# Keys and queries with their two rotated halves on alternate partitions: rotation by two DMAs, weights reordered on GpSimd

**Profiler page.** How to read it: one execution, slowest core, us unless ns; L and a number is a source line. 1 busy time by engine, 2 the same in 40 slices (tenths; PEclk the granted TensorE clock), 3 DMA queues, 4 the chain that set the end, 5 groups by cost and what they waited for, 6 DMA issues and landing times. The chain is left out here.

```text
span 254.5 us, 4762 instructions; the slowest of 8 cores (249.7 to 254.5 us)
## 1 busy us (share of the span) xinstructions
PE 232.0 (91%) x1756; PEld 151.8 (60%) x1756; DVE 193.0 (76%) x312; ACT 157.4 (62%) x196; POOL 122.4 (48%) x62
## 2 busy tenths in 40 slices
PE   7697799897999989995999999999999999999982
PEld 3253375442776656652857566664767676769871
DVE  5959698758797889755876949594979797977345
ACT  2669698967497739770677539574776192727111
POOL 8910299283650995069706980299219930000000
PEclk9979999997999999996788888888888888888885
DMA  4477566678879988998799888998998888787500
GB/s 124 121 166 178 142 161 141 155 176 201 207 174 229 186 205 203 219 218 200 163 222 199 204 196 178 214 193 205 213 219 190 188 185 194 161 188 177 144 3 21
DMA packets 26855, 44.94 MB, mean 177 GB/s; under 512 B 5840, under 2 KB 9296, under 8 KB 26192
## 3 DMA queue, kind: packets, MB, share of 16 engines
q1 hardware_dynamic: 25584, 42.90, 74.4%
q10 hardware_dynamic: 1248, 1.74, 2.6%
HBM read 3.59 MB, written 0.13 MB: 15 GB/s over the span
## 5 line engine op out<-in xcount | busy, mean ns | idle before, releaser
L648 DVE CUSTOM_DVE_ANT_0 prob_t<-sc_ps,toe_t 128x1024 f32<-128x1024 f32 x64 | 76.6, 1214 | 37.7 <-PE sc_ps L432 19.0
L878 ACT ACTIVATE prob_t<-prob_t,neg_max_t,neg_p_t 128x2048 f32<-128x2048 f32 x30 | 62.6, 2088 | 43.7 <-DVE neg_max_t L656 43.7
L432 PE MATMUL sc_ps<-raw_t 64*128 64x512 f32 x256 | 72.6, 689 | 8.7 <-DVE neg_max_h_t L648 6.9
L375 POOL TENSOR_TENSOR raw_t<-raw_t,rope_t_t 128x1152 f32<-128x1152 f32 x14 | 36.9, 2639 | 81.1 <-DMA rot_t<-raw_t 81.1
L670 DVE STREAM_TRANSPOSE prob_t<-prob_t 128x1024 f32<-128x1024 f32 (+1 forms) x46 | 70.4, 1555 | 4.3 <-ACT prob_t L878 4.3
L451 PEld LDWEIGHTS o_ps<-pM_t,v_t 128*64 128x64 f32 x1024 | 63.7, 151 | 13.9 <-issue 13.8
L451 PE MATMUL o_ps<-pM_t,v_t 128*64 128x128 f32 x1024 | 67.8, 298 | 1.3 <-DMA pM_t<-prob_t 1.2
L432 PEld LDWEIGHTS sc_ps<-raw_t 64*128 64x128 f32 x256 | 25.7, 207 | 32.6 <-issue 32.2
L396 PEld LDWEIGHTS g_ps<-wv_t,xM_t 128*128 128x128 f32 x256 | 34.4, 209 | 17.2 <-issue 15.9
L396 PE MATMUL g_ps<-wv_t,xM_t 128*128 128x128 f32 x256 | 37.3, 299 | 0.5 <-ACT wv_t L801 0.5
L379 POOL TENSOR_TENSOR raw_t<-raw_t,rot_t 128x1152 f32<-128x1152 f32 x14 | 37.0, 2640 | 1.1
(11 more groups left out here) (94 smaller groups left out, 119.6 us busy)
## 6 DMA issues: line engine op xcount, KB each, us to landing
pM_t<-prob_t SPq DMA_DIRECT2D x224, 128.0 KB, 2.4
rot_t<-raw_t SPq DMA_DIRECT2D x20, 288.0 KB, 4.5
rot_t<-raw_t SPq DMA_DIRECT2D x24, 144.0 KB, 2.5
pM_t<-prob_t SPq DMA_DIRECT2D x24, 64.0 KB, 2.1
xT_t<-xT ACTq DMA_DIRECT2D x4, 256.0 KB, 5.9
v_t<-wv SPq DMA_DIRECT2D x2, 256.0 KB, 4.1
wo_t<-wo SPq DMA_DIRECT2D x2, 256.0 KB, 4.0
pM_t<-prob_t ACTq DMA_DIRECT2D x8, 64.0 KB, 2.0
```

The costliest lines, as they stand in the source:

```text
L375: nc.gpsimd.tensor_tensor(r, r, half_of(cos_t, half), ALU.mult).then_inc(pool_step, 1)
L432: mm = nc.tensor.matmul(sc_ps[:, 2 * h + c], k[rows, qt, HALF:HK], k[rows, half, W * c:W * c + W], start=True, stop=True)
L648: vec.tensor_tensor_reduce(prob[u % 2][h][:, HALF * half:HALF * half + HALF], sc_ps[:, 2 * h:2 * h + 2].rearrange("p a b -> p (a b)"), toe ...
L878: sca.activation(to, scores, ACT.Exp, bias=neg_max[:, u % 2, h:h + 1], scale=neg_p[:, 2 * (u // 2) + h:2 * (u // 2) + h + 1], accum_out=ro ...
```

**Old kernel.**

- time, median of 3 (us): 256.57 (256.3 to 261.17)
- profiled execution: its time / span of its slowest core (us): 256.3 / 254.5
- span, core by core (us): 249.7 to 254.5
- TensorE matmul busy: 232.0 us, 91%
- VectorE busy: 193.0 us, 76%
- ScalarE busy: 157.4 us, 62%
- GpSimd busy: 122.4 us, 48%
- mean granted TensorE clock, core by core: 0.874 to 0.960
- DMA: 44.94 MB, 26855 packets, 177 GB/s
- copies into `rot`: 24 of 144 KB and 20 of 288 KB

**Reference program.**

```python
def _rope(t, c, s):
    d2 = t.shape[-1] // 2
    t1, t2 = (t[..., :d2], t[..., d2:])
    return jnp.concatenate([t1 * c - t2 * s, t1 * s + t2 * c], axis=-1)
...
qkv = (x @ qkv_w.T).reshape(Bb, Ss, 3, H, D)          # Ss = 2048, H = 16, D = 64
q, k, v = ...
ang = pos[:, None] * rope_freqs[None, :]
q, k = _rope(q, cos(ang), sin(ang)), _rope(k, cos(ang), sin(ang))
scores = jnp.einsum('bhqd,bhkd->bhqk', q, k) * SCALE
kb = -p * jnp.log1p(a * dist)                          # p, a: one number per head
attn = jax.nn.softmax(scores + kb[None], axis=-1)
out = jnp.einsum('bhqk,bhkd->bhqd', attn, v) @ out_w.T
x = _layernorm(x + out)
x = _layernorm(x + x @ sign(weight).T)
```

**Change tried.** The channels of a head are now laid so that channel f of the first half is on partition 2f and channel f of the second half on partition 2f+1. The rotation exchanges even with odd partitions: two DMAs of 64 partitions each, where there were four of 32. The columns of the key and query weights must come in that order. They now land in the third bias tile (`toe[2]`, not written before 39 us) and GpSimd copies them into `wk` and `wq` in the new order: first pair 0 (128 columns each), then pair 1, then pairs 2 to 7 (768 columns each). TensorE waits for these copies (`paired`) and no longer for the DMAs, and ScalarE's first write of the third bias tile waits for the last of them. The selectors get the same order. The counts for which the readers of `rot` wait are halved. All sizes of the matmuls and passes stay.

```diff
--- before.py
+++ after.py
@@ -144,6 +144,7 @@
+        wk_land, wq_land = toe[2][:, 0:H * D], toe[2][:, H * D:2 * H * D]
         mixed_first = pM[:, 1, 1].rearrange("p i n q -> p (i n q)")
@@ -160,7 +161,7 @@
         sel_done, xM_done = sem("sel_done"), sem("xM_done")
-        w1_in = sem("w1_in")
+        w1_in, paired = sem("w1_in"), sem("paired")
         warmed, tables_done, tables_act = (sem(n) for n in ("warmed", "tables_done", "tables_act"))
@@ -248,10 +249,8 @@
             queue.wait_ge(k_added, 2 * (pair - 1))
-            for r in range(4):
-                src = r ^ 1
-                queue.dma_start(rot[32 * r:32 * r + 32],
-                                raw[pair % K_RING][32 * src:32 * src + 32]).then_inc(rot_in[0], 16)
+            for x in range(2):
+                queue.dma_start(rot[x::2], raw[pair % K_RING][1 - x::2]).then_inc(rot_in[0], 16)
@@ -259,10 +258,8 @@
                 queue.wait_ge(k_added, half + 1)
-            for r in range(4):
-                src = r ^ 1
-                queue.dma_start(half_of(rot, half)[32 * r:32 * r + 32],
-                                half_of(raw[pair], half)[32 * src:32 * src + 32]).then_inc(rot_in[half], 16)
+            for x in range(2):
+                queue.dma_start(half_of(rot, half)[x::2], half_of(raw[pair], half)[1 - x::2]).then_inc(rot_in[half], 16)
@@ -274,12 +271,12 @@
             spread(far_c, "distances", 2, far_in)
-            sp.dma_start(wk[:, 0:P], a["wkT"][:, 0:P]).then_inc(wk0_in, 16)
-            sp.dma_start(wq[:, 0:P], a["wqT"][:, 0:P]).then_inc(wq0_in, 16)
+            sp.dma_start(wk_land[:, 0:P], a["wkT"][:, 0:P]).then_inc(wk0_in, 16)
+            sp.dma_start(wq_land[:, 0:P], a["wqT"][:, 0:P]).then_inc(wq0_in, 16)
             spread(p_all, "bias_p", H, p_in)
             spread(a_all, "bias_a", H, a_in)
-            sp.dma_start(wk[:, P:2 * P], a["wkT"][:, P:2 * P]).then_inc(w1_in, 16)
-            sp.dma_start(wq[:, P:2 * P], a["wqT"][:, P:2 * P]).then_inc(w1_in, 16)
+            sp.dma_start(wk_land[:, P:2 * P], a["wkT"][:, P:2 * P]).then_inc(w1_in, 16)
+            sp.dma_start(wq_land[:, P:2 * P], a["wqT"][:, P:2 * P]).then_inc(w1_in, 16)
             sp.dma_start(ident[:], a["ident"][:, :]).then_inc(ident_in, 16)
@@ -307,8 +304,8 @@
             rotate_half(sp, 0, 1)
-            sp.dma_start(wk[:, 2 * P:], a["wkT"][:, 2 * P:]).then_inc(wk_in, 16)
-            sp.dma_start(wq[:, 2 * P:], a["wqT"][:, 2 * P:]).then_inc(wk_in, 16)
+            sp.dma_start(wk_land[:, 2 * P:], a["wkT"][:, 2 * P:]).then_inc(wk_in, 16)
+            sp.dma_start(wq_land[:, 2 * P:], a["wqT"][:, 2 * P:]).then_inc(wk_in, 16)
             rotate_half(sp, 1, 0)
@@ -337,29 +334,39 @@
             nc.gpsimd.iota(dist[:], [[1, TOE]], 0, 1, allow_small_or_imprecise_dtypes=True).then_inc(counted, 1)
-            nc.gpsimd.iota(sel[:].rearrange("p (g w) -> p g w", g=4), [[0, 4], [1, 32]], 0, -1,
+            nc.gpsimd.iota(sel[:].rearrange("p (h f x) -> p h f x", h=2, x=2), [[0, 2], [1, 32], [0, 2]], 0, -1,
                            allow_small_or_imprecise_dtypes=True).then_inc(picked, 1)
             pool.wait_ge(picked, 5)
-            groups = (sel[:].rearrange("p (n g w) -> p n g w", n=2, g=2),
-                      sel_sin[:].rearrange("p (n g w) -> p n g w", n=2, g=2))
-            nc.gpsimd.tensor_scalar(groups[1][:, :, 0], groups[0][:, :, 0], -1.0, None, ALU.mult
-                                    ).then_inc(sel_done, 1)
-            nc.gpsimd.tensor_copy(groups[1][:, :, 1], groups[0][:, :, 1]).then_inc(sel_done, 1)
+
+            def pair_up(first, last, landed, count):
+
+                for to, land, on in ((wk, wk_land, landed[0]), (wq, wq_land, landed[-1])):
+                    pool.wait_ge(on, count)
+                    cut = slice(P * first, P * last)
+                    nc.gpsimd.tensor_copy(to[:, cut].rearrange("p (n f x) -> p n f x", x=2, f=32),
+                                          land[:, cut].rearrange("p (n x f) -> p n f x", x=2, f=32)
+                                          ).then_inc(paired, 1)
+
+            pair_up(0, 1, (wk0_in, wq0_in), 16)
+            nc.gpsimd.tensor_scalar(sel_sin[:, 0::2], sel[:, 0::2], -1.0, None, ALU.mult).then_inc(sel_done, 1)
+            nc.gpsimd.tensor_copy(sel_sin[:, 1::2], sel[:, 1::2]).then_inc(sel_done, 1)
             pool.wait_ge(p_in, 16)
             nc.gpsimd.tensor_scalar(a_all[:], a_all[:], 0.01, None, ALU.max).then_inc(params, 1)
+            pair_up(1, 2, (w1_in,), 32)
             for r in range(4):
                                       ).then_inc(xM_done, 1)
+            pair_up(2, NPAIR, (wk_in,), 32)
             steps = 0
@@ -368,10 +375,10 @@
                         wait_for_keys(pool, pair, (half,))
-                        pool.wait_ge(rot_in[half], 64 * (pair + 1))
+                        pool.wait_ge(rot_in[half], 32 * (pair + 1))
                     elif half == 0:
                         wait_for_keys(pool, pair, (0, 1))
-                        pool.wait_ge(rot_in[0], 64 * (pair + 1))
+                        pool.wait_ge(rot_in[0], 32 * (pair + 1))
                     nc.gpsimd.tensor_tensor(r, r, half_of(cos_t, half), ALU.mult).then_inc(pool_step, 1)
@@ -477,12 +484,12 @@
             mm.then_inc(warmed, 1)
-            pe.wait_ge(wk0_in, 16)
+            pe.wait_ge(paired, 1)
             for job in START:
                 else:
-                    pe.wait_ge(wq0_in, 16)
+                    pe.wait_ge(paired, 2)
                     pe.wait_ge(xqT_in, 16)
@@ -500,7 +507,7 @@
             pe.wait_ge(xT_in[3], 16)
-            pe.wait_ge(w1_in, 32)
+            pe.wait_ge(paired, 4)
             for job in SECOND:
@@ -520,7 +527,7 @@
             score(3)
-            pe.wait_ge(wk_in, 32)
+            pe.wait_ge(paired, 6)
             for job in GROUP_4:
@@ -622,7 +629,7 @@
             steps[dve_step] += 1
-            dve.wait_ge(rot_in[0], 64)
+            dve.wait_ge(rot_in[0], 32)
             chain(vec.tensor_tensor(t, t, half_of(sin_t, 0), ALU.mult), dve_step)
@@ -695,7 +702,7 @@
             vec.tensor_tensor(along, r, half_of(cos_t, 1), ALU.mult).then_inc(dve_step, 1)
-            dve.wait_ge(rot_in[1], 64)
+            dve.wait_ge(rot_in[1], 32)
             vec.tensor_tensor(t, t, half_of(sin_t, 1), ALU.mult).then_inc(dve_step, 1)
@@ -857,6 +864,8 @@
                     return
+                if n == 2:
+                    act.wait_ge(paired, 6)
                 if n >= TOE_RING:
```

**Predicted.** TensorE was taken to bound the steady loop. From 256.6 us, plus 0.6 us for weight reordering at the start, minus 0.7 us for regrouping that starts sooner, came 256.5 us, range 253.5 to 259.0 us.

**After the run.** The edit saved 5.6% of the run time.

| | before | after |
|---|---|---|
| time, median of 12 (us) | 257.12 | 242.49 |
| ratio, 95% interval | | 0.9439 (0.9396 to 0.9481) |
| profiled execution: time / span of its slowest core (us) | 256.3 / 254.5 | 243.88 / 242.1 |
| spans, core by core (us) | 249.7 to 254.5 | 236.5 to 242.1 |
| mean granted clock, core by core | 0.874 to 0.960 | 0.955 to 0.986 |

The range on record, 253.5 to 259.0 us, missed.

What follows compares the result with a forecast made beforehand.

Steps and rivals of the forecast that it cites:

- TensorE bounds the steady loop, and its matmuls are unchanged: Steady state, pairs 3 to 7: TensorE is busy 26.20 to 26.75 of 27 us, so it bounds; matmuls stay the same.
- the bytes stay and the DMA engines are 0.90 busy, so the copies gain nothing: Rotations in the steady loop: same bytes, DMA engines 0.90 busy; no gain in DMA time was counted.
- the term for the DMA time of a rotation: Rotation copies in the steady loop: bytes unchanged, so no saving entered the sum.
- a rotated half earlier gives nothing, as it is 5.7 us early: Pair 3's first half: GpSimd ends at 90.8 us, its score starts 5.7 us later; earlier keys gain nothing by themselves.
- two issues fewer free the queue, 0 to 2 us: SyncE's queue: two issues fewer save about 1.7 us per pair; regrouping starts sooner, 0.7 us likely for the whole loop.
- the weight reordering costs 0.6 us at the start: Before the first projection: GpSimd's copies move it to about 8.0 us; partly hidden, counted as 0.6 us.
- halved DMA rate by alternate partitions: Rotation DMAs at half rate delay regrouping, some 1.5 us per pair for five pairs: about 265 us; slower, chance 0.06.
- the clock of 0.81: Later steady window: TensorE's mean granted clock between its two levels, with 26.75 of 27 us busy.

**Why the prediction missed: a rotation's bytes stayed, but its DMA time halved.**

**The main cause.** The forecast was 256.5 us, no change; measured were 242.5 us, a ratio of 0.944. A copy between groups of neighbouring partitions in one half of the 128 ran at half the rate of one that touches partitions from all 128. The 9216-byte packets of a rotation, the copy of a pair's keys and queries from `raw` into `rot`, took 692 ns before and 353 ns after; 128 of them over 16 engines are 5.5 us and 2.8 us. The regrouping copies of a pair's two units (a unit is one pair and 128 queries), which stand behind it on the same queue, are 2048 packets of 2048 bytes at 147 ns, 18.8 us. Before, a pair thus asked the DMA engines for 24.3 us, and a pair can run in 12.2 + 11.8 = 24.0 us where nothing hinders it; after, it asks for 21.6 us. Before, the regrouping behind each rotation came late, VectorE waited for it (9.9 us on a core of mean clock 0.960), TensorE waited for VectorE, and TensorE's granted clock fell; after, on a core of mean clock 0.974, no such wait is left, and the time between the same two products fell from 121.4 to 108.1 us.

With four DMAs per rotation instead of two, but each spread over all 128 partitions, the kernel took 243.5 to 244.4 us; with four alternate-partition DMAs that stay inside one half it took 256.1 us, ratio 0.997 (0.992 to 1.002). With the layout and the four issues of before but half the bytes in each rotation from pair 3 on, one execution took 246.95 us. That the packet time is the cause rests on these runs; the chain from late regrouping to the clock is read from the traces.

The Trainium skill, "SBUF — State Buffer", section "Door 1: The DMA port swizzle", says that bandwidth depends on how many of the 16 SBUF ports the partitions reach, and that partitions 0 to 31 and 0 to 63 both reach eight, 0 to 127 all sixteen. By that rule the old copies use 8 ports and the new ones 16, and the traces agree: 692 and 353 ns; 691 ns with alternation inside one half; 718 to 722 ns with 64 neighbouring partitions; 351 ns with partitions four apart.

**Step: TensorE bounds the steady loop, and its matmuls are unchanged.** As a reading of the slowest core it held: 26.75 us busy of 27 us at a clock of 0.81. What failed is that its time was taken as given. In nine units of the loop the same 940 matmuls kept TensorE busy 117.97 us on the slowest core before, at a clock of 0.86, and 102.84 us after, at 1.00. And on the core of mean clock 0.960 TensorE did not bound every step: in one of 15.9 us it was 13.11 us busy, while the DMA engines were at 0.96.

**Step: the bytes stay and the DMA engines are 0.90 busy, so the copies gain nothing.** This is the step that failed: the term for the DMA time of a rotation was put at nothing. The busy share was read as a fixed cost of 42.90 MB, but it is time held, 189.3 us of 16 engines before and 167.5 us after. The share alone would not have told it: in nine units of the loop it was 0.91 before and still 0.88 after, as the loop is faster. The sign was VectorE's waits, up to 3.7 us each, for regrouping copies that stood behind a rotation.

**Step: a rotated half earlier gives nothing, as it is 5.7 us early.** Held as far as the traces go: it became 7.0 us early, and in the one step of before where TensorE's matmuls waited for GpSimd the late keys alone cost 0.1 us. No run brought the keys sooner by themselves. The slack is smaller than it looks, though: with GpSimd 2.3 us slower per half the changed kernel took 252.7 and 253.3 us; SyncE's queue then waited for GpSimd before it issued the next rotation, 11.4 us on one core, and TensorE's matmuls waited for keys, 4.7 us.

**Step: two issues fewer free the queue, 0 to 2 us.** Right in size. The issues of a rotation went from 3.38 to 1.2 us, and two DMAs of 64 neighbouring partitions in place of four, with nothing else changed but the exchange, gave a ratio of 0.9932 (0.9896 to 0.9968), 1.7 us. That it comes from regrouping that starts sooner is not shown: VectorE's wait for regrouping was 10.7 us there, on a core of clock 0.962, and 9.9 us before. Part of the 3.38 us came with slow packets: the last of a rotation's four issues took about 1.35 us before, and 0.6 us where packets were fast.

**Step: the weight reordering costs 0.6 us at the start.** About right: the first projection moved from 7.30 to 8.05 us, the first score by some 0.4 us (medians of the cores, 21.2 and 21.65 us). One copy was mis-sized, without a price: the second of 768 columns took 2.13 us, where 1 to 1.5 us were counted. With the reordering in place and slow packets the ratio was 0.997 (0.992 to 1.002), so over the whole kernel it costs at most some 0.4 us, if the new layout gains nothing by itself.

**The rival that was named, halved DMA rate by alternate partitions,** named the right lever with the wrong sign: the rate doubled.

**The clock carries much of the gain.** The prediction took the clock of 0.81 as given. On the slowest core of before it was 0.99 up to 117.6 us, where TensorE had idled 2.47 us for VectorE, and 0.81 from 121.4 to 202.4 us; on the slowest core of after it was 1.00 in all of the nine units between the same two products. There the whole gain of 13.5 us is shorter matmuls, 15.1 us less busy time, and TensorE idled 1.6 us more. On the cores of mean clock 0.960 and 0.974 the 13.3 us are 6.8 us of shorter matmuls (0.94 against 1.00 in these units) and 6.5 us of less idle time. The clock went with TensorE's waits and not with the packets themselves: in the changed kernel with GpSimd slowed, packets stayed at 353 to 354 ns, TensorE's matmuls waited 2.1 to 4.7 us a core for keys, and the cores' mean clocks were 0.898 to 0.955 against 0.955 to 0.986. No run held the clock fixed, so how much of the gain it gives by itself stays open.

**What to carry to other kernels.**

When two DMAs of equal bytes may be laid out differently, look which partitions one transfer touches on both sides: 32 or 64 neighbours ran at half the rate of a set spread over all 128, and a change of channel order can be enough to get there. Read a DMA share near 0.9 together with the waits for the smaller copies queued behind a large one. When TensorE looks like the bound at a low clock, look for what it waited for before the clock fell: here the same matmuls took 117.97 us with such waits and 102.84 us without. The regrouping copies of this kernel still go from 32 neighbours to 32 neighbours, at 147 ns for 2048 bytes, which is the slow rate (13.9 bytes per ns against 26.1 of the new rotations and 13.3 of the old); whether they can be spread was not tried.

**What was unexpected of the hardware.**

- Alternate partitions in a DMA cost nothing: a packet of 9216 bytes took 691 ns with alternation inside one half, 692 ns without.
- Four DMAs issued one after another, two in each half of the partitions, did not add up to the rate of four spread ones (691 against 351 ns a packet). The Trainium skill, "SBUF — State Buffer", section "Can I just issue two DMAs to hit both halves?", says that such transfers serialize; the two DMAs of 64 neighbouring partitions, one in each half (718 to 722 ns), agree.
- SyncE's issue instructions themselves got longer in some kernels with slow packets: 16.3 to 16.6 us for 20 rotation issues before, and 11.4 to 11.7 us for 20 with spread partitions. Only the later ones of a rotation's four were long, the last 1.35 us; with two DMAs of 64 neighbouring partitions, whose packets were just as slow, no issue took over 0.61 us.
